# A two-layer graph transformer on eight cores: first weight load moved to the head of its queue, four unit loads held back, every engine's order rewritten

## Chip, cores and metric

The kernel runs on the 8 cores of one Trainium2 chip. Each core has 8 of the 64 graphs (called units here) and all the weights, and no core talks to another. The metric is the device time in microseconds of the slowest core.

## What is computed

Two pre-norm residual layers are applied to `x`, which is 64 x 128 x 256, with one 128 x 128 adjacency matrix `adj`:

```python
h = jnp.maximum(_layernorm(x), 0.0)
# graph attention
h = h @ W;  s1 = h @ a1;  s2 = h @ a2
e = leaky_relu(s1[:, :, None] + s2[:, None, :], 0.2) * adj
x = x + elu(softmax(e) @ h + beta * h)
h = jnp.maximum(_layernorm(x), 0.0)
# attention with 8 heads of 32, masked by adj
q, k, v = h @ w_qkv
o = softmax(where(adj == 0, -inf, q @ k.T * 32**-0.5)) @ v
o = o @ w_proj + b_proj
x = x + o + (layernorm(o) * ln_gamma + ln_beta)
```

## The kernel before

One core does its 8 units in one long program without loops. All engines run lists that were written out by hand, one call a line, and are joined by semaphores; tables at the top of the file (`turns(...)`) hold for each kind of step the place of a unit in its list, so that a waiting engine knows the count to wait for, and on which engine a step stands (`Z_POOL`, `Z_DVE`, `V_ACT` and so on). The bank tables (`Z_BANK`, `HW_BANK` and so on) say which of the eight PSUM banks a result goes to.

A unit goes through these stages, with the line of the call in the kernel before:

- Its 128 KB of `x` are loaded. SP's queue carries units 0 and 1 one by one (`load_x_unit`, L271) and units 2 and 3, then 4 and 5, as pairs (`load_x_pair`, L274). ScalarE's queue carries in this order `a` (L683), `W` (256 KB, L684), `adj`, `beta`, units 6 and 7, and `w_qkv` (768 KB, L688). SP goes on with `w_proj` when `w_qkv` is there.
- VectorE takes statistics (`layer_stats`, L919; `layer_moments`, L925). `centred` makes `z` on GpSimd (L1279) or VectorE (L931), TensorE turns it (`z_turn`, L354), ScalarE copies it with a relu (`h_copy`, L706).
- TensorE turns `W` (`w_turn`, L331) and `a` (`a_turn`, L322). ScalarE copies the turned `W` (`w_t_copy`, L700) and VectorE the turned `a` (`a_copy`, L882). `w_times_a` (L339) makes two more columns of `W`, which VectorE copies into place (`wa_copy`, L887).
- `gat_product` (L360) is h times those columns. For units 0 and 1 it is split into the product without the two columns and `gat_sums`. ScalarE copies the result (`hw_copy`, L719) and adds the scores (`leaky`, L723). VectorE masks them and takes the row maximum (`e0_masked`, L951). Exponent (L729) and scaling (`p0_scale`, L735) are ScalarE's. TensorE turns the matrix (`p0_turn`, L383), VectorE copies it (L969) and `att0` (L387) is the product with it. `h_exp` (L739), `elu_low` (L975) and `elu_high` (L981) end the first layer.
- For the second layer `norm` (L937 on VectorE, L1285 on GpSimd), a turn, `h_high` (L712) and `h_low` (L944) give a pair of parts. `q_product`, `k_product` and `v_product` (L313) are twelve matmuls each for a pair of units, with weights that were split in two parts as well (`wq_high` L692 on ScalarE, `wq_low` L900 on VectorE and L1249 on GpSimd).
- `scores` (L437), `maxima` (L1004), `p_exp` (L761), `p_turn` (L445), a copy (L769 or L1012), `av` (L462), the row sums' inverse spread and turned (`inv_spread` L1296 on GpSimd and L1020 on VectorE; `inv_turn` L473; `inv_copy` L773 or L1024), `normalise` (L1032) and `proj` (L478, L481) are the attention. `x1_beta` (L1291) adds `ln_beta` to the residual on GpSimd.
- The last layer norm: statistics on VectorE, `add_eps` (L1261) and `inverse_std` (L1274) on GpSimd, `centre` (L1037) and `residual` (L1044) on VectorE, `scale_y` (L1302) and `add_residual` (L1307) on GpSimd for units 0 to 6, `result(7)` (L1051) on VectorE for unit 7. SP stores every unit (L294).

`keep_warm(bank, n)` (L487) is n matmuls on zeros, which nobody reads. Five, three, one and two of them stand between the first steps, so that TensorE is not idle there.

```python
            load_x_unit(0)
            load_x_unit(1)
            load_x_pair(1)
            load_x_pair(2)

            sp.wait_ge(wq_loaded, 16)
```

Of the kernel before, what the change touches and what calls it, by code (L numbers as in the profile page):

```python
# [21 lines left out]
def turns(*order):  # L22
# [4 lines left out]
WQ_LOW_POOL = turns(2)  # L27
WQ_LOW_DVE = turns(0, 1)
V_ACT = turns(1, 0, 3)
V_DVE = turns(2)  # L30
Q_ACT = turns(0, 1, 2)
Q_DVE = turns(3)
K_ACT = turns(0, 1, 2)
K_DVE = turns(3)
P_T_ACT = turns((3, 0), (1, 0), (2, 0), (2, 1), (5, 0), (5, 1), (6, 0), (6, 1), (7, 1), (7, 0))
P_T_DVE = turns((0, 0), (0, 1), (1, 1), (3, 1), (4, 1), (4, 0))
INV_T_ACT = turns(1, 3, 0, 2, 5, 7)
INV_T_DVE = turns(4, 6)
POOL_RESULTS = turns(0, 1, 4, 3, 2, 5, 6)
DVE_RESULTS = turns(7)  # L40
INV_REP_POOL = turns(0, 1, 2, 4, 5, 6, 7)
INV_REP_DVE = turns(3)
GAT_PRODUCTS = turns(1, 0, 3, 2, 5, 4, 7, 6)
S2_TURNS = turns(1, 0, 3, 2, 5, 4, 7, 6)
P0_TURNS = turns(1, 0, 3, 2, 5, 4, 7, 6)
ATT0S = turns(1, 0, 3, 2, 4, 5, 7, 6)
Q_PRODUCTS = turns(0, 1, 2, 3)
K_PRODUCTS = turns(0, 1, 2, 3)
SCORES = turns(0, 1, 3, 2, 4, 5, 6, 7)
P_TURNS = turns((0, 0), (0, 1), (1, 0), (3, 0), (1, 1), (3, 1), (2, 0), (4, 1), (5, 0), (2, 1), (4, 0), (5, 1), (6, 0), (6, 1), (7, 1), (7, 0))  # L50
V_PRODUCTS = turns(1, 0, 2, 3)
INV_TURNS = turns(1, 3, 0, 2, 4, 6, 5, 7)
AVS = turns(0, 1, 3, 2, 4, 5, 6, 7)
PROJS = turns(0, 1, 4, 2, 3, 5, 6, 7)
HS = turns(0, 1, 3, 2, 4, 5, 7, 6)
HW_COPIES = turns(1, 0, 3, 2, 5, 4, 7, 6)
LEAKYS = turns(1, 0, 2, 3, 5, 4, 7, 6)
P0_EXPS = turns(1, 0, 2, 3, 5, 4, 6, 7)
P0_SCALES = turns(1, 0, 2, 3, 4, 5, 7, 6)
WQ_HIGHS = turns(0, 1, 2)  # L60
H_EXPS = turns(1, 0, 3, 2, 4, 5, 7, 6)
H_HIGHS = turns(1, 0, 2, 3, 4, 5, 6, 7)
# [49 lines left out]

def gat_transformer(nc, x, adj, gat_w, gat_a, gat_beta, w_qkv, w_proj, b_proj, ln_gamma, ln_beta, out):
# [14 lines left out]
    with ExitStack() as ctx:  # L128
# [116 lines left out]
        p0_ready, p0_turned, p0_t_ready, att0_done = sem("p0_ready"), sem("p0_turned"), sem("p0_t_ready"), sem("att0_done")  # L245
# [22 lines left out]
        def _(sp):  # L268
# [8 lines left out]
            load_x_unit(1)  # L277
            load_x_pair(1)
# [10 lines left out]
            def store(u):  # L289
# [16 lines left out]
        @block.tensor
        def _(pe):
# [1103 lines left out]
```

## Time and profile before

| what | us |
|---|---|
| median of 2 runs | 86.23 (86.01 and 86.45) |
| the profiled execution, device time | 86.67 |
| its span, slowest core (core 0) | 84.9 |
| outside the span in that execution (86.67 - 84.9) | 1.77 |
| spans of the eight cores | 81.6 to 84.9 |
| TensorE / VectorE / ScalarE / GpSimd busy on core 0 | 74.5 / 65.2 / 58.6 / 41.3 |

Each timeline row gives the start and the length in microseconds from the first instruction of the core, then the engine, the line, the operation and its operands. PE is TensorE, PEld its weight loads, DVE VectorE, ACT ScalarE, POOL GpSimd, SPq and ACTq the DMA queues' issuing sides. A float32 matmul other than a turn is one instruction in the program's order and x2 in the profile.

### The profile page before, as it was taken

What the parts mean: (1) busy time and instruction counts of PE and PEld (TensorE: products, weight loads), DVE (VectorE), ACT (ScalarE), POOL (GpSimd) and SP (SyncE); (2) the same over time, 40 slices, a digit from 0 to 9 for tenths busy, and PEclk for the clock granted to TensorE, in tenths of its full rate; (3) what the DMA queues carried; (4) which work ended last, traced back from release to release, by engine and by line L of the source; (5) the groups of instructions that cost most, each with busy time, mean ns of one, the idle gap of its engine ahead of it and who ended that gap; (6) DMA issues with size and microseconds to landing.
All of it is one profiled execution on the core that took longest, in us unless ns stands there. A gap on an engine that the chain in (4) does not pass through costs nothing.

```text
span 84.9 us, 2108 instructions; the slowest of 8 cores (81.6 to 84.9 us)
## 1 busy us (share of the span) xinstructions
PE 74.5 (88%) x655; PEld 59.0 (70%) x656; DVE 65.2 (77%) x298; ACT 58.6 (69%) x223; POOL 41.3 (49%) x88
## 2 busy tenths in 40 slices
PE   4996999998997887899999999999999999999300
PEld 1324798865665874889898879888978788968100
DVE  3343025989999799999896877999999999755960
ACT  0330406799998654999999999799748799971000
POOL 5292009940375397028501009316276067998750
PEclk9999999999999999999999999999999999999995
DMA  0889814470000000000000000000101002011103
GB/s 20 191 221 264 251 74 135 51 62 4 8 4 0 0 0 0 0 0 0 8 0 0 8 0 8 0 0 4 62 0 44 26 0 66 8 62 62 62 0 124
DMA packets 3525, 3.87 MB, mean 46 GB/s; under 512 B 310, under 2 KB 3258, under 8 KB 3514
## 3 DMA queue, kind: packets, MB, share of 16 engines
q1 hardware_dynamic: 2548, 2.36, 11.5%
q10 hardware_dynamic: 966, 1.38, 5.8%
q8 instruction: 5, 0.08, 0.4%
q14 instruction: 6, 0.05, 0.2%
HBM read 2.69 MB, written 1.05 MB: 44 GB/s over the span
## 4 chain that ended last, share of the span: by engine, by line
PE 65%; ACT 9%; DVE 9%; DMA 7%; issue 3%; POOL 2%; ACTq 1%; DVEq 0%
PE bank L313 17%; PE bank L445 7%; PE bank L481 7%; DMA wx<-in_L_gnn_W_dram 7%; PE score L437 6%; PE bank L360 4%; PE bank L462 4%; PE bank L387 3%; ACT hw L719 3%; PE bank L354 2%; DVE e L951 2%; PE bank L478 2%; PE bank L473 2%; DVE z L937 2%; ACT p L729 2%
## 5 line engine op out<-in xcount | busy, mean ns | idle before, releaser
L761 ACT ACTIVATE p<-masked,neg_max 128x128 f32<-128x128 f32 x64 | 24.8, 394 | 0.4 <-DVE neg_max L1004 0.4
L1004 DVE CUSTOM_DVE_ANT_0 masked<-score,mask_add 128x128 f32<-128x128 f32 x64 | 14.3, 285 | 1.0 <-PE score L437 0.8
L761 ACT ACTIVATION_READ_ACCUMULATOR p<-masked,neg_max 128x1 f32 x64 | 12.3, 193 | 0.0
L1274 POOL TENSOR_TENSOR rstd<-var_eps,minus_half 128x1 f32<-128x1 f32 (+1 forms) x18 | 10.9, 608 | 1.4
L1291 POOL TENSOR_TENSOR xs<-x,lnb_m 128x512 f32<-128x512 f32 x4 | 5.1, 1287 | 8.7 <-DVE x L981 8.6
L313 PE MATMUL bank<-h_hi,wq_lo 128*128 128x256 f32 x28 | 8.4, 299 | 0.8 <-DVE h_lo L944 0.8
L360 PE MATMUL bank<-wx,h 128*128 128x258 f32 (+2 forms) x36 | 8.6, 379 | 0.0
L481 PE MATMUL bank<-wp,inv_t 128*128 128x256 f32 x32 | 8.1, 379 | 0.0
L445 PE MATMUL bank<-ident,p 128*128 128x128 f32 x52 | 7.8, 276 | 0.1
L313 PE MATMUL bank<-h_hi,wq_hi 128*128 128x256 f32 x28 | 7.8, 280 | 0.0
L313 PE MATMUL bank<-h_lo,wq_hi 128*128 128x256 f32 x28 | 7.8, 280 | 0.0
L360 PEld LDWEIGHTS bank<-wx,h 128*128 128x128 f32 x36 | 6.6, 206 | 0.9 <-ACT h L706 0.2
L1279 POOL TENSOR_SCALAR z<-xs,moments 128x256 f32<-128x256 f32 x3 | 3.6, 1199 | 7.3 <-DVE moments L925 7.3
L487 PE MATMUL bank<-warm 128*128 128x512 bf16 x13 | 6.1, 591 | 1.2 <-DVE warm L1054 1.2
L1296 POOL COPY inv_rep<-inv_sum 128x256 f32<-128x256 f32 x7 | 2.8, 398 | 8.8 <-DVE inv_sum L1016 8.8
L445 PEld LDWEIGHTS bank<-ident,p 128*128 128x128 f32 x52 | 5.8, 141 | 1.1 <-issue 0.5
L354 PE MATMUL bank<-ident,z 128*128 128x128 f32 x26 | 5.7, 305 | 0.9 <-DVE z L937 0.7
L919 DVE BATCH_NORM_STATS2 stats<-xs 128x6 f32<-128x256 f32 x8 | 3.2, 420 | 4.2 <-DMA xs<-in_x_dram 4.2
L1261 POOL TENSOR_TENSOR var_eps<-moments,eps 128x1 f32<-128x1 f32 (+1 forms) x18 | 3.7, 205 | 5.2 <-DVE moments L925 5.2
L313 PEld LDWEIGHTS bank<-h_hi,wq_lo 128*128 128x128 f32 x28 | 5.3, 189 | 1.3 <-issue 1.2
L481 PEld LDWEIGHTS bank<-wp,inv_t 128*128 128x128 f32 x32 | 5.5, 190 | 0.5
L437 PE MATMUL score<-k,q 32*128 32x128 f32 x128 | 5.8, 296 | 0.0
(141 smaller groups left out, 210.9 us busy)
## 6 DMA issues: line engine op xcount, KB each, us to landing
out_dram<-exp_h SPq DMA_DIRECT2D x8, 128.0 KB, 1.8
wq<-in_L_gnn_w_qkv_dram ACTq DMA_DIRECT2D x1, 768.0 KB, 9.3
xs<-in_x_dram SPq DMA_DIRECT2D x2, 256.0 KB, 6.7
xs<-in_x_dram SPq DMA_DIRECT2D x2, 128.0 KB, 3.1
wx<-in_L_gnn_W_dram ACTq DMA_DIRECT2D x1, 256.0 KB, 5.9
xs<-in_x_dram ACTq DMA_DIRECT2D x1, 256.0 KB, 7.8
wp<-in_L_gnn_w_proj_dram SPq DMA_DIRECT2D x1, 256.0 KB, 2.8
lnb<-in_L_gnn_ln_beta_dram SPq DMA_DIRECT2D x1, 128.0 KB, 4.5
```

The source lines that it names most:

```text
L313: mm = pe.matmul(dst, lhs(i, c), rhs(j, c), start=(n == 0), stop=(n == 3 * C - 1))
L354: mm = pe.transpose(bk[Z_BANK[k][u]][:, c * N:(c + 1) * N], z[u][:, c * P:(c + 1) * P], ident[:, :])
L360: mm = pe.matmul(bk[HW_BANK[u]][:, first:last], h[g][:, c, b * N:(b + 1) * N], wx[:, c, first:last], start=(c == 0), stop=(c == C - 1))
L437: mm = pe.matmul(bk[j][:, c * N:(c + 1) * N], q[g][rows, c, tok], k[g][rows, c, tok], start=True, stop=True)
L445: mm = pe.transpose(dst[:, i, :], p[u % NP][:, s * HC + i, :], ident[:, :])
L481: mm = pe.matmul(dst, o_t[u][:, c * N:(c + 1) * N], wp[:, c, :], start=False, stop=(c == C - 1))
L487: pe.matmul(bk[bank][:, :], warm[:, 0:P], warm[:, :], start=True, stop=True)
L761: ins = act.activation(p[u % NP][:, at, :], masked[u % 2][:, at, :], ACT.Exp, scale=-1.0, bias=neg_max[u][:, s, j, c:c + 1], accum_out=sum ...
L1004: ins = dve.tensor_tensor_reduce(masked[u % 2][:, s * HC + j * C + c, :], src[:, j, c, :], mask_add[:, :], 1.0, HIGHEST, ALU.add, ALU.min, ...
L1261: pool.tensor_tensor(var_eps[k][g][:, cols], moments[k][g][:, cols, 1], eps[:, cols], ALU.add).then_inc(eps_added[k], 1)
L1274: pool.tensor_tensor(rstd[k][g][:, cols], var_eps[k][g][:, cols], minus_half[:, cols], ALU.pow).then_inc(rstd_ready[k], 1)
L1291: pool.tensor_tensor(xs[g][:, :, :], x1[g][:, :, :], lnb_m1[:, :].unsqueeze(1).broadcast_to([P, PAIR, D]), ALU.add).then_inc(x1b_ready, 1)
```

## The change

Nothing in the arithmetic changes. The diff has these parts:

1. On ScalarE's queue `W` is issued ahead of `a`.
2. On SP's queue a wait for `W` stands ahead of the two pair loads.
3. TensorE waits for `W` right after eight warming matmuls, and `w_turn` comes ahead of the first `z_turn` and of `a_turn`.
4. `a_copy` and `wa_copy` go from VectorE to ScalarE.
5. Every engine's list, the banks and the share of the engines are new. `p0_scale` of units 1, 5 and 7 goes from ScalarE to GpSimd, `centred(0)` from GpSimd to VectorE, `wq_low(0)` from VectorE to GpSimd, `norm` 1, 2 and 7 from VectorE to GpSimd (and 0 the other way), four more `inv_spread` and two more `inv_copy` to VectorE, one more v copy to VectorE, and one more copy of turned exponents to ScalarE.
6. At the end `proj(6)` stands ahead of `inv_turn(7)` and `av(7)`, GpSimd's `add_residual(6)` ahead of the last `add_eps`, and `store(7)` is issued by ScalarE.

```diff
-WQ_LOW_POOL = turns(2)
-WQ_LOW_DVE = turns(0, 1)
+P0_POOL = turns(1, 5, 7)
+P0_ACT = turns(0, 2, 3, 4, 6)
+WQ_LOW_POOL = turns(0, 2)
+WQ_LOW_DVE = turns(1)
...
             load_x_unit(0)
             load_x_unit(1)
+
+            sp.wait_ge(w_loaded, 16)
             load_x_pair(1)
             load_x_pair(2)
...
             def p0_turn(u):
-                pe.wait_ge(p0_ready, P0_SCALES[u])
+                if u in P0_POOL:
+                    pe.wait_ge(p0_pool, P0_POOL[u])
+                else:
+                    pe.wait_ge(p0_act, P0_ACT[u])
...
+            act.dma_start(wx[:, :, 0:D], gat_w.rearrange("(c p) f -> p c f", p=P)).then_inc(w_loaded, 16)
             act.dma_start(a_sb[:, :], gat_a.rearrange("(i d) a -> i (d a)", i=2)).then_inc(a_loaded, 16)
-            act.dma_start(wx[:, :, 0:D], gat_w.rearrange("(c p) f -> p c f", p=P)).then_inc(w_loaded, 16)
...
+            def a_copy():
+                act.wait_ge(a_turned, 1)
+                act.activation(a_t[:, :, :], bk[WA_BANK][:, 0:2 * C].rearrange("p (c i) -> p c i", i=2), ACT.Copy).then_inc(a_t_ready, 1)
...
+            store(7)
...
+            def p0_scale(u):
+                g, b = of(u)
+                pool.wait_ge(inv0_ready, INVERSES_0[u])
+                pool.tensor_scalar(p0[u][:, :], p0[u][:, :], inv_sum0[g][:, b:b + 1], 1.0, ALU.mult, ALU.mult).then_inc(p0_pool, 1)
```

TensorE's first matmuls before, up to the product for unit 1 (`wx` is `W` with its two extra columns, `w_t` the turned `W`, `a_t` the turned `a`):

```order
L487 MATMUL bank<-warm 128x512 x5
L322 MATMUL bank<-ident,a_sb 128x2 x2
L487 MATMUL bank<-warm 128x512 x3
L354 MATMUL bank<-ident,z 128x128 x2
L487 MATMUL bank<-warm 128x512
L331 MATMUL bank<-ident,wx 128x128 x4
L487 MATMUL bank<-warm 128x512 x2
L354 MATMUL bank<-ident,z 128x128 x2
L360 MATMUL bank<-wx,h 128x256 x2
L339 MATMUL bank<-a_t,w_t 128x2 x4
```

And the same stretch now:

```order
L492 MATMUL bank<-warm 128x512 x8
L333 MATMUL bank<-ident,wx 128x128 x4
L492 MATMUL bank<-warm 128x512
L356 MATMUL bank<-ident,z 128x128 x2
L492 MATMUL bank<-warm 128x512
L324 MATMUL bank<-ident,a_sb 128x2 x2
L492 MATMUL bank<-warm 128x512 x2
L356 MATMUL bank<-ident,z 128x128 x2
L341 MATMUL bank<-a_t,w_t 128x2 x4
L362 MATMUL bank<-wx,h 128x256 x2
```

The turn of `W` moved from the sixth place to the second, the turn of `a` from the second to the sixth, and `w_times_a` is ahead of the first product.

VectorE before, from the first pair's statistics to the first masked scores (`e_1`):

```order
L919 BN_STATS stats_1<-xs 128x6 x2
L887 COPY wx<-bank 128x2x2
L891 TENSOR_SCALAR mask_add<-adj_sb 128x128
L925 BN_AGGR moments_1<-stats_1 128x2 x2
L931 TENSOR_SCALAR z<-xs,moments_1 128x256
L919 BN_STATS stats_2<-xs 128x6 x2
L925 BN_AGGR moments_2<-stats_2 128x2 x2
L951 ISA e_1,max_0<-e_1,adj_sb 128x128
```

And now (`e_0` is the first):

```order
L935 BN_STATS stats_1<-xs 128x6 x2
L941 BN_AGGR moments_1<-stats_1 128x2 x2
L947 TENSOR_SCALAR z<-xs,moments_1 128x256 x2
L935 BN_STATS stats_2<-xs 128x6 x2
L941 BN_AGGR moments_2<-stats_2 128x2 x2
L947 TENSOR_SCALAR z<-xs,moments_2 128x256
L967 ISA e_0,max_0<-e_0,adj_sb 128x128
```

The copy of the two columns and the mask are gone from here, and two more `centred` stand ahead of the first masked scores, which are still behind the statistics of the second pair (`stats_2`, units 4 and 5).

GpSimd's last six instructions before, for units 6 and 7 (`exp_h` is the output tile, `z` the residual):

```order
L1261 TENSOR_TENSOR var_eps_3<-moments_3,eps 128x1
L1274 TENSOR_TENSOR rstd_3<-var_eps_3,minus_half 128x1
L1302 TENSOR_TENSOR exp_h<-exp_h,rstd_3 128x256
L1261 TENSOR_TENSOR var_eps_3<-moments_3,eps 128x1
L1274 TENSOR_TENSOR rstd_3<-var_eps_3,minus_half 128x1
L1307 TENSOR_TENSOR exp_h<-exp_h,z 128x256
```

And now:

```order
L1279 TENSOR_TENSOR var_eps_3<-moments_3,eps 128x1
L1292 TENSOR_TENSOR rstd_3<-var_eps_3,minus_half 128x1
L1325 TENSOR_TENSOR exp_h<-exp_h,rstd_3 128x256
L1330 TENSOR_TENSOR exp_h<-exp_h,z 128x256
L1279 TENSOR_TENSOR var_eps_3<-moments_3,eps 128x1
L1292 TENSOR_TENSOR rstd_3<-var_eps_3,minus_half 128x1
```

The addition of unit 6's residual no longer stands behind unit 7's inverse deviation.

## Rows read from the trace of the kernel before

**Rows 1.** Spans and granted clock by core, two of eight cores.

```profile
core 0: 84.9 us, clock 0.987
core 1: 81.6 us, clock 0.990
```

**Rows 2.** Timelines of cores 0 and 1, VectorE: the first masked scores.

```profile
14.99 0.50 DVE L951 CUSTOM_DVE_ANT_0 e<-e,adj_sb 128x128 f32<-128x128 f32 x1 [1.14 <-ACT e L723]
...
11.74 0.48 DVE L951 CUSTOM_DVE_ANT_0 e<-e,adj_sb 128x128 f32<-128x128 f32 x1 [1.14 <-ACT e L723]
```

**Rows 3.** Chain of core 0 (start, length, what), first pieces.

```profile
1.30 5.91 DMA wx<-in_L_gnn_W_dram
...
8.37 0.85 PE bank L487 x2
```

**Rows 4.** Chain of core 1, from the turn of W.

```profile
6.04 0.44 PE bank L331 x4
6.48 0.43 PE bank L487 x2
...
7.13 0.86 PE bank L360 x4
7.99 0.79 PE bank L339 x8
8.78 1.77 PE bank L360 x12
```

**Rows 5.** Timeline of core 1: statistics of the first pair, first copies of products.

```profile
7.01 0.75 DVE L919 BATCH_NORM_STATS2 stats<-xs 128x6 f32<-128x256 f32 x2 [2.01 <-DMA xs<-in_x_dram]
...
10.12 0.93 ACT L719 ACTIVATE hw<-bank,rstd 128x258 f32<-128x258 f32 x2 [2.58 <-PE bank L360]
```

**Rows 6.** DMA issues: KB, median us to landing; cores 0 and 1.

```profile
xs<-in_x_dram SPq DMA_DIRECT2D x2, 256.0 KB, 6.7
...
wx<-in_L_gnn_W_dram ACTq DMA_DIRECT2D x1, 256.0 KB, 3.2
```

**Rows 7.** Windows, core 0: busy PE, PEld, DVE, ACT, POOL; clock, DMA, GB/s.

```profile
0.00:4.70 4.70, 3.52 (x10) 1.15 (x10) 1.35 (x6) 1.18 (x1) 2.13 (x14) 1.00 0.50 115
0.00:12.00 12.00, 9.87 (x34) 5.46 (x35) 3.06 (x11) 2.65 (x4) 4.21 (x18) 1.00 0.67 180
33.20:78.30 45.10, 44.70 (x509) 38.40 (x510) 40.10 (x210) 39.51 (x166) 21.20 (x43) 1.00 0.05 17
```

**Rows 8.** Timeline of core 0, VectorE beside GpSimd.

```profile
25.43 1.28 POOL L1249 TENSOR_TENSOR wq_lo<-wq,wq_hi 128x512 fp32r<-128x512 f32 x1
26.13 0.72 DVE L951 CUSTOM_DVE_ANT_0 e<-e,adj_sb 128x128 f32<-128x128 f32 x1
26.78 0.28 DVE L951 CUSTOM_DVE_ANT_0 e<-e,adj_sb 128x128 f32<-128x128 f32 x1
30.34 1.92 DVE L937 TENSOR_SCALAR z<-x,neg_mean,rstd 128x256 f32<-128x256 f32 x2
30.84 2.55 POOL L1291 TENSOR_TENSOR xs<-x,lnb_m 128x512 f32<-128x512 f32 x2
32.19 1.35 DVE L951 CUSTOM_DVE_ANT_0 e<-e,adj_sb 128x128 f32<-128x128 f32 x1
```

**Rows 9.** Groups by line, core 0 (busy us, mean ns): `inv_spread` on VectorE.

```profile
L1020 DVE COPY inv_rep<-inv_sum 128x256 f32<-128x256 f32 x1 | 0.3, 294 | 0.0
```

**Rows 10.** Timeline of core 0, the end.

```profile
77.11 0.42 DVE L1032 TENSOR_TENSOR inv_t<-bank,inv_t 128x256 f32<-128x256 f32 x1
...
80.21 0.48 DVE L1037 SCALAR_TENSOR_TENSOR exp_h<-bank,moments,gamma 128x256 f32<-128x256 f32 x1
81.24 0.72 POOL L1307 TENSOR_TENSOR exp_h<-exp_h,z 128x256 f32<-128x256 f32 x1
81.31 0.93 DVE L1051 SCALAR_TENSOR_TENSOR exp_h<-exp_h,rstd,z 128x256 f32<-128x256 f32 x1 [0.28 <-POOL rstd L1274]
82.27 0.81 SPq L294 DMA_DIRECT2D out_dram<-exp_h  x2
```

More of the change, by code:

```diff
@@ new lines @@
+RESIDUALS = turns(0, 1, 2, 3, 4, 5, 6, 7)
+CENTRES = turns(0, 1, 2, 3, 4, 5, 6, 7)
+NEG_MEANS = {0: 1, 1: 2, 2: 3, 3: 3, 4: 4, 5: 4, 6: 5, 7: 5}
+X1_BETAS = turns(1, 3, 0, 2)
+Y_SCALES = turns(0, 1, 2, 3, 4, 5, 6)
+Z_POOL = [turns(5, 7),
+          turns(1, 2, 5, 4, 6, 7)]
+Z_DVE = [turns(0, 1, 3, 2, 4, 6),
+         turns(0, 3)]
+Z_TURNS = [turns(0, 1, 3, 2, 5, 4, 6, 7),
+           turns(0, 1, 3, 2, 5, 4, 7, 6)]
+STATS = [turns(0, 1, 2, 3, 4, 5, 7, 6),
+         turns(0, 1, 2, 3, 4, 5, 7, 6),
+         turns(0, 1, 2, 3, 4, 5, 6, 7)]
@@ new lines, in _ @@
+            scores(3)
+            pe.wait_ge(inv_t_dve, INV_T_DVE[0])
+            p_turn(1, 1)
+            pe.wait_ge(k_act, K_ACT[2])
+            z_turn(1, 6)
+            pe.wait_ge(p_t_dve, P_T_DVE[1, 0])
+            av(0)
+            v_product(2)
+            wait_qk(2)
+            pe.wait_ge(max_ready, MAXIMA[3, 1])
+            scores(5)
+            pe.wait_ge(h_hi_ready, H_HIGHS[6])
+            pe.wait_ge(h_lo_ready, H_LOWS[6])
+            p_turn(2, 0)
+            wait_h1(3)
+            q_product(3)
@@ L640, in _ @@
[L640 to L656 removed]
+            pe.wait_ge(p_t_act, P_T_ACT[3, 1])
@@ L657, in _ @@
+            proj(2)
+            pe.wait_ge(p_t_act, P_T_ACT[5, 0])
+            inv_turn(4)
+            av(3)
+            p_turn(5, 1)
+            wait_qk(3)
+            pe.wait_ge(y_ready, CENTRES[1])
+            scores(6)
+            pe.wait_ge(y_ready, CENTRES[2])
+            p_turn(4, 1)
+            pe.wait_ge(o_t_ready, NORMALISED[3])
+            proj(3)
+            pe.wait_ge(p_t_act, P_T_ACT[4, 1])
+            inv_turn(5)
+            av(4)
             pe.wait_ge(max_ready, MAXIMA[6, 0])
@@ L1057, in _ @@
             layer_stats(0, 0)
-            a_copy()
             layer_moments(0, 0)
+            centred(0)
             layer_stats(0, 1)
@@ L1084, in _ @@
-            inverse_0(0)
-            centred(5)
-            dve.wait_ge(beta_ready, 1)
             p0_t_copy(1)
-            wq_low(0)
-            p0_t_copy(0)
+            elu_low(0)
+            e0_masked(2)
+            elu_high(0)
+            negate_max_0(2, 3)
+            layer_stats(1, 0)
+            wq_low(1)
+            layer_moments(1, 0)
             elu_low(1)
-            e0_masked(2)
-            e0_masked(3)
-            negate_max_0(2, 3)
-            wq_low(1)
+            inverse_0(2, 3)
@@ L1155, in _ @@
+            layer_moments(1, 6, 7)
+            h_low(5)
+            h_low(4)
+            v_copy(1)
+            maxima(1, 0)
+            maxima(1, 1)
+            inverse(0)
+            p_t_copy(0, 0)
             maxima(2, 1)
             maxima(2, 0)
+            h_low(7)
+            inv_copy(0)
+            p_t_copy(1, 0)
+            maxima(3, 0)
+            maxima(3, 1)
+            normalise(0)
+            p_t_copy(1, 1)
+            h_low(6)
+            inverse(1)
+            inv_spread(1)
@@ L1348, in _ @@
             norm(6)
+            norm(7)
+            x1_beta(0)
+            inv_spread(0)
+            x1_beta(2)
             inv_spread(2)
@@ L1353, in _ @@
             add_residual(0)
-            inv_spread(4)
             add_eps(2, 1)
@@ L1357, in _ @@
             scale_y(1)
+            add_eps(2, 2)
+            inverse_std(2, 2)
+            inv_spread(5)
             add_residual(1)
-            inv_spread(5)
+            scale_y(2)
+            add_residual(2)
+            add_eps(2, 3)
+            inverse_std(2, 3)
+            scale_y(3)
+            add_residual(3)
             add_eps(2, 4)
```

769 lines of the change are left out of this document (352 added, 417 removed).

## The prediction

> **What bounds the kernel now.** I read the spans of the cores first. They differ by 3.3 us on equal work: 84.9 on core 0 and 81.6 on core 1 [rows 1]. The timelines say where that comes from. VectorE's first masked scores start at 14.99 on core 0 and at 11.74 on core 1 [rows 2]. What follows takes 84.9 - 14.99 = 69.9 us on the one and 81.6 - 11.74 = 69.9 on the other. So the kernel is a head whose length differs from core to core, and a body of 69.9 us that doesn't. The slowest core's head is the metric's.
>
> The chain of core 0 begins with the load of `W`, issued at 1.30 and there at 7.21 [rows 3]. On core 1 the same load took 3.2 us, so it was there at about 4.5 [rows 6]. The reader is also to see a second loss in these chains: two warming matmuls of 512 columns take 0.85 on core 0 after that wait and 0.43 on core 1 [rows 3, 4]. 0.43 for one is 1.2 GHz and 0.21 is 2.4 GHz, although the window's clock column says 1.00 [rows 7]. TensorE had been idle waiting for `W` on core 0, and works at the lower level when it comes.
>
> The window over the body comes last. From 33.2 to 78.3 TensorE is busy for 44.7 of 45.1 us, VectorE for 40.1 and ScalarE for 39.5 [rows 7]. There TensorE sets the pace and VectorE has 5 us to spare. Time saved ahead of the body is kept if the body stays as dense.
>
> **The head: W's landing.** `W` is now issued at 0.72 (the first issue on this queue was `a`'s; `W` at 1.30 stood behind it), and only units 0 and 1 are issued beside it. Those three loads are 4 x 128 KB, 0.52 MB. Core 0 moved 4.7 x 115 = 0.54 MB in its first 4.7 us [rows 7], so at that rate `W` is there at about 4.7. Bounds: 4.0 (core 1's 3.2 us from the earlier issue, 0.72 + 3.2, and a little) and 6.6 (core 0's 5.91 from 0.72, which holds if the held-back loads were not what delayed it). I take 4.7, since bytes and rate agree, and let the slowest core be 0.4 later.
>
> **The head: TensorE's and ScalarE's chain.** Eight warming matmuls of 0.43 at the lower level cover 1.18 to 4.6, so TensorE hardly idles for `W`. Then, with the durations of core 1's chain [rows 4]: the turn of `W` 0.44, or 0.88 if still at the lower level (I take 0.85), to 5.55; one warming matmul at the lower level 0.43; then a turn of z (two turns of 128 columns, half of the four of `W`: 0.22), a warming matmul 0.21, the turn of `a` about 0.3 (an estimate: its two small turns are dearer than their columns, between 0.1 and 0.4), two warming matmuls 0.43, a turn 0.22, together 1.8, to 7.4. `w_times_a` 0.79, to 8.2. The product of unit 0 0.86, a warming matmul 0.21, the product of unit 1 0.86, to 10.1. `gat_sums(0)` is half of what 1.77 holds beyond a product, (1.77 - 0.86) / 2 = 0.45, to 10.6. From the first `hw_copy` to the first masked scores core 1 needed 11.74 - 10.12 = 1.6 [rows 2, 5], and ScalarE's next four steps are of the same kinds. That gives 12.2.
>
> `a_copy` and `wa_copy` on ScalarE stand where it waits for TensorE anyway, so I cost them at nothing. Without that cover they are two small copies, each below the 0.46 of an `hw_copy` [rows 5]; I allow 0 to 0.9.
>
> **The head: the wait on SP.** Behind the new wait stand both pair loads, then `w_proj` and the rest, which waited for `w_qkv` in any case. The pairs were issued from 1.65 on and landed 6.7 later by the median [rows 6]; they are now issued from 4.75 on, 3.1 later. VectorE waits for them: the statistics of units 2 to 5 stand ahead of the first masked scores. The bounds: all input up to `w_qkv` is 2.16 MB, which is 12 x 180, so before all of it was there by 12.0 [rows 7]. If the DMA engines stay fed, the last of it is no later now, and the second pair, issued last, lands at 10.5 to 11.5. If a pair still needs 6.7 to 7.0 from its issue at 5.2, it is 12.2. I take 11.0, nearer to the row of bytes. Behind it VectorE has two statistics, 0.75 [rows 5], and two aggregations and one `centred`, estimated at 0.55 since the heavier `norm` takes 0.5 [rows 8]: 1.3. So the masked scores can start at 12.3. ScalarE's side said 12.2; the later one holds, 12.3, and with 0.7 for the slowest core (0.4 of `W`, and the lower clock for a little longer) 13.0. Against 14.99 that is **-2.0**. The bounds are 11.9 (-3.1) and 14.9 (0).
>
> By the Trainium skill, DMA: Bandwidth & Descriptors, section Queues, rings and completion order, each DMA engine goes round between its queues packet by packet. By that rule the pairs share with `w_qkv` half and half from about 6.6 on, and the second lands near 10.8; the sum would be the same within 0.2.
>
> **The body.** TensorE's work is the same, but for three warming matmuls in place of five behind the first masked scores (0.4). The longer part of the middle, before 33.2, is a chain over ScalarE and VectorE, and there the trace shows something that the new order moves. A masking step takes 0.28 alone, but 0.72 beside GpSimd's `wq_low`, and 1.35 beside `x1_beta`. Of two `norm` in 1.92 the first is done in the 0.5 before `x1_beta` starts at 30.84, so the second takes 1.4. Each of the three slow ones ends within 0.15 of GpSimd's instruction (`x1_beta` is two of 1.28) [rows 8]. That is 0.44 + 0.9 + 1.07 = 2.4 us. Now `norm(2)` is GpSimd's and `x1_beta` comes after `norm` 4 and 5, so up to 2.0 of it goes. But `wq_low(0)` joins `wq_low(2)` on GpSimd, 2 x 1.28, next to masking steps and `elu_low` on VectorE: up to 2.6 comes. VectorE also gets more in the dense part: four `inv_spread` at 0.29 [rows 9] and two `inv_copy` at about 0.42, the time of a `normalise` of that size [rows 10], 2.0 us, about levelled by ScalarE's relief elsewhere; it has 5 us to spare, so I cost it at nothing. `v_product(0)`, twelve matmuls, moves ahead of `scores(0)`, out of the dense part into one with holes, which can bring up to 1.4. I take **-0.4** for the body, bounds -3 and +4.
>
> **The end.** `result(7)` took 0.93 beside `add_residual(6)`; `centre`, the same kind of instruction, took 0.48 [rows 10]. With the residual ahead of it, -0.45. The last two stores were issued one after the other in 0.81 [rows 10]; now one is left, -0.4. Against that, TensorE had `proj(6)` between `av(7)` and `proj(7)`, and now waits for `normalise(7)`: 0.42 [rows 10] and two hand-overs, estimated at 0.07 each, less the bias matmul it does meanwhile (0.12), +0.4. Sum **-0.4**, bounds -1.0 and +0.4.
>
> **The sum.** 86.67 - 2.0 - 0.4 - 0.4 = 83.9 device time, with the 1.77 outside the span unchanged. The profiled execution is 0.4 above the median of 86.23; its late `W` is part of the gain, and in the other runs the slowest core's `W` was presumably a little earlier, but the new head's length doesn't depend on that. So 83.9 stands, 2.7% below the median. A measurement here tells about 2% from no change: 84.5 and 87.95 are the marks.
>
> **Rivals.** (1) The held-back pairs take the place of `W`. For it: they are issued 3.1 us later and 6.7 was the median to landing. Against it: core 1 had the first pair at 7.0 [rows 5] and started the masked scores only at 11.7. The second pair lands at 12.2, the masked scores start at 13.5, on the slowest core at 14.2: 86.67 - 0.8 - 0.4 = 85.5. (2) The change doesn't do what it says: `W` is late on the slowest core for a reason other than SP's loads (the eight cores load at once, and `adj`, units 6 and 7 and `w_qkv` still follow right behind it). It lands at 6.5, TensorE idles from 4.6 and works at the lower level for some us after: the head is about 14.8, 86.67 - 0.2 - 0.4 = 86.1. (3) Slower: VectorE loses to GpSimd in the middle. The two `wq_low` in a row (2.56) hold masking and `elu_low` steps, q's first product waits for the first of them, every `inv_spread` on VectorE is a copy within SBUF that may wait for a GpSimd instruction of 0.6 to 1.3 (four at 0.6 are 2.4), and 2.0 of new work comes with it: 2.6 + 2.4 + 2.0 = 7 at worst, of which 5 us of slack hide 2. 86.67 - 2.0 - 0.4 + 5.0 = 89.3, and from +3.7 on it is over the mark. Against it: the same list takes `norm` and `x1_beta` apart, worth up to 2.0.
>
> The Trainium skill, SBUF — State Buffer, section Who interferes with whom, states the lock behind this: a DVE instruction with two SBUF inputs or in a two-port mode and a GpSimd instruction exclude each other for a whole instruction. By that rule `elu_low`, masking and `inv_spread` all may wait, which is rival 3's list; rows 8 show it for masking and `norm`, and none of the rows shows it for `elu_low`.
>
> **How the numbers follow.** Forecast 0.56, (1) 0.20, (2) 0.12, (3) 0.12. The forecast's own range is 82.3 to 85.2. Faster by over 2%: 0.56 x 0.9 + 0.20 x 0.3 + 0.12 x 0.2 = 0.59. Slower by over 2%: about 0.10, nearly all from (3). Within 2%: 0.31. The range that holds 8 in 10 goes from 82.2 to 86.7: below it is a body that also fills its holes, above it most of (3).
>
> **What would show it.** Right: `W` there by 5.2 on every core, eight spans within 1.5 us of each other, the first masked scores at 12 to 13, the second pair by 11.5, `result(7)` under 0.6. Wrong: the first masked scores waiting for the load of `x` beyond 13.5; warming matmuls at 0.43 after the turn of `W`; masking or `elu_low` steps over 1 us beside GpSimd's `wq_low`; TensorE with holes after `scores(0)`. A body longer than 69.9 us would refute the middle, a head over 14 the first step.

## The result, and the profile after

| | before | after |
|---|---|---|
| median, same chip | 86.36 us (10 runs) | 87.31 us (11 runs, 86.27 to 88.18) |
| ratio | | 1.013, 95% interval 1.007 to 1.019 |
| profiled execution: device time, slowest span | 86.67, 84.9 | 86.27, 84.5 |

Some of these runs showed one die at a lower clock and are left out of the ratio. Forecast was 83.9, faster; the kernel became about 1.3% slower. The profiled execution of after is the fastest of its eleven, and that of before stood above its median, so the two spans must not be compared as they stand; the stretches inside them can be.

Spans and granted clock of after, beside [rows 1]:

```profile
core 0: 81.3 us, clock 0.992
...
core 5: 84.5 us, clock 0.969
...
core 7: 82.2 us, clock 0.988
```

Cores 1, 2, 3, 4 and 6 have 0.968 to 0.974; before had 0.978 to 0.990 on all eight. In the ten other executions of after the slowest core stood at 0.951 to 0.956. A lower clock is something new, and the chain of core 5, the slowest, says what surrounds it (start, length, what; beside [rows 3, 4]):

```profile
0.73 3.82 DMA wx<-in_L_gnn_W_dram
...
4.57 7.69 DMA xs<-in_x_dram
...
12.28 0.76 DVE stats L935 x2
...
13.78 0.71 PE bank L356 x4
...
15.62 0.43 PE bank L492
16.05 2.66 PE bank L362 x8
```

`W` is there at 4.55. The load of the first held-back pair is issued at 4.57, as soon as SyncE sees `W`, and takes 7.69. From there the chain is VectorE's and then TensorE's. The timeline of VectorE on core 5 shows the work between that pair and the first masked scores (L967; beside [rows 2, 5]):

```profile
12.28 0.75 DVE L935 BATCH_NORM_STATS2 stats<-xs 128x6 f32<-128x256 f32 x2 [6.38 <-DMA xs<-in_x_dram]
13.06 0.25 DVE L941 BATCH_NORM_AGGREGATE moments<-stats 128x2 f32<-128x6 f32 x2
13.35 0.65 DVE L947 TENSOR_SCALAR z<-xs,moments 128x256 f32<-128x256 f32 x2
13.92 0.74 DVE L935 BATCH_NORM_STATS2 stats<-xs 128x6 f32<-128x256 f32 x2
14.70 0.25 DVE L941 BATCH_NORM_AGGREGATE moments<-stats 128x2 f32<-128x6 f32 x2
14.98 0.35 DVE L947 TENSOR_SCALAR z<-xs,moments 128x256 f32<-128x256 f32 x1
15.27 0.29 DVE L967 CUSTOM_DVE_ANT_0 e<-e,adj_sb 128x128 f32<-128x128 f32 x1
```

Two things are to be seen. The first pair, not the second, is what VectorE waits for (6.38 us; the second pair's statistics follow at 13.92 without a wait). And 3.0 us of VectorE's own work stand between its landing and the masked scores. On all eight cores the pair came at 10.4 to 12.3 (before 7.0 to 7.8) and the masked scores 3.0 us behind it, at 13.4 to 15.3.

TensorE meanwhile ran out of work. Its timeline on cores 5, 0, 7 and 3, in this order, where it next gets a matmul (in brackets the idle time before it and who ended it):

```profile
13.78 0.71 PE L356 MATMUL bank<-ident,z 128*128 128x128 f32 x4 [3.29 <-DVE z L947]
...
11.95 0.71 PE L356 MATMUL bank<-ident,z 128*128 128x128 f32 x4 [1.41 <-DVE z L947]
...
12.84 0.71 PE L356 MATMUL bank<-ident,z 128*128 128x128 f32 x4 [2.19 <-DVE z L947]
...
12.51 0.71 PE L356 MATMUL bank<-ident,z 128*128 128x128 f32 x4 [1.15 <-DVE z L947]
```

And windows of cores 5 and 0, core 5 first (busy PE, PEld, DVE, ACT, POOL; granted clock, DMA share, GB/s):

```profile
14.00:15.00 1.00, 1.00 (x7) 0.67 (x5) 0.93 (x5) 0.64 (x2) 0.36 (x1) 0.68 0.85 126
15.00:16.00 1.00, 1.00 (x5) 0.83 (x5) 1.00 (x6) 0.72 (x4) 0.95 (x1) 0.50 1.33 74
...
17.00:18.00 1.00, 1.00 (x4) 0.78 (x4) 0.25 (x2) 0.19 (x1) 1.00 (x2) 0.61 1.07 83
...
15.00:16.00 1.00, 0.94 (x8) 0.62 (x6) 0.49 (x4) 0.95 (x5) 1.00 (x2) 1.00 0.00 0
```

After 3.29 idle us core 5 worked for over 3 us at half the full clock, 1.2 GHz (a warming matmul in it takes 0.43, as in the chain above); after 1.41 idle us core 0 stayed at 2.4 GHz. The length of the hole alone does not sort the cores: core 7 stayed at a granted clock of 1.00 after 2.19 idle us, and core 3 stood at 0.50 from 14 to 16 after 1.15. Split at the first masked scores and at the first `scores`:

| stretch | before, all cores | after, cores 0 and 7 | after, the six others |
|---|---|---|---|
| start to first masked scores | 11.7 to 15.0 | 13.4, 14.3 | 14.0 to 15.3 |
| masked scores to `scores(0)` | 18.1 | 17.5 | 18.7 to 18.9 |
| `scores(0)` to the end | 51.7 to 52.0 | 50.4 | 50.4 to 50.5 |
| body (the last two) | 69.8 to 70.1 | 67.9 | 69.2 to 69.3 |

So the new orders gave 2.0 us in the body. 1.4 of that went on six of eight cores with the clock, and the head, which was to shrink by 2, grew: its mean over the cores went from 12.9 to 14.4, and the latest from 15.0 to 15.3. The end of the body on core 5, beside [rows 10]:

```profile
80.22 0.43 DVE L935 BATCH_NORM_STATS2 stats<-bank 128x6 f32<-128x256 f32 x1 [0.95 <-PE bank L486]
80.69 0.18 DVE L941 BATCH_NORM_AGGREGATE moments<-stats 128x2 f32<-128x6 f32 x1
...
80.95 0.19 POOL L1279 TENSOR_TENSOR var_eps<-moments,eps 128x1 f32<-128x1 f32 x1
...
81.31 0.41 DVE L1060 TENSOR_TENSOR z<-bank,xs 128x256 f32<-128x256 f32 x1
81.81 0.48 DVE L1067 SCALAR_TENSOR_TENSOR exp_h<-exp_h,rstd,z 128x256 f32<-128x256 f32 x1
82.33 0.37 ACTq L800 DMA_DIRECT2D out_dram<-exp_h  x1
```

`result(7)` takes 0.48 (0.93 before) and starts 1.59 behind the start of the last statistics. The last issue takes 0.37 (two in 0.81 before). Before, the last statistics started at 79.34 on core 0, and `result(7)` 1.97 behind them:

```profile
79.34 0.42 DVE L919 BATCH_NORM_STATS2 stats<-bank 128x6 f32<-128x256 f32 x1
```

### The profile page after: what moved, and what is told of

It is laid out like the page before. It is cut to its first block, busy times and chain, and to the rows that moved or that the text cites. A ratio compares the mean times of both kernels' runs of the same rounds, so it can differ in the third digit from the quotient of the medians.

```text
span 84.5 us, 2113 instructions; the slowest of 8 cores (81.3 to 84.5 us)
## 1 busy us (share of the span) xinstructions
PE 73.7 (87%) x656; PEld 59.2 (70%) x656; DVE 64.4 (76%) x300; ACT 58.1 (69%) x220; POOL 43.0 (51%) x89
## 4 chain that ended last, share of the span: by engine, by line
PE 54%; DVE 24%; DMA 14%; issue 4%; POOLq 1%; ACT 0%; POOL 0%; DVEq 0%
PE bank L315 14%; DMA xs<-in_x_dram 9%; PE bank L450 8%; DVE masked L1020 5%; PE bank L362 5%; PE score L442 5%; DMA wx<-in_L_gnn_W_dram 5%; PE bank L486 4%; DVE stats L935 3%; PE bank L356 3%; PE bank L392 3%; PE bank L467 3%; DVE x L991 2%; DVE x L997 2%; DVE moments L941 1%
## 5 line engine op out<-in xcount | busy, mean ns | idle before, releaser
L1020 DVE CUSTOM_DVE_ANT_0 masked<-score,mask_add 128x128 f32<-128x128 f32 x64 | 14.2, 286 | 0.9 <-PE score L442 0.8
L315 PE MATMUL bank<-h_hi,wq_lo 128*128 128x256 f32 x32 | 9.6, 299 | 0.5 <-DVE h_lo L960 0.5
L450 PE MATMUL bank<-ident,p 128*128 128x128 f32 x64 | 9.4, 280 | 0.0
L315 PE MATMUL bank<-h_hi,wq_hi 128*128 128x256 f32 x32 | 9.0, 280 | 0.0
L315 PE MATMUL bank<-h_lo,wq_hi 128*128 128x256 f32 x32 | 9.0, 280 | 0.0
L450 PEld LDWEIGHTS bank<-ident,p 128*128 128x128 f32 x64 | 6.9, 140 | 1.5 <-issue 0.6
L789 ACT ACTIVATE p_t<-bank 128x512 f32<-128x512 f32 x11 | 6.3, 592 | 2.0 <-PE bank L450 2.0
L356 PEld LDWEIGHTS bank<-ident,z 128*128 128x128 f32 x30 | 3.7, 140 | 4.5 <-DVE z L947 3.4
L315 PEld LDWEIGHTS bank<-h_lo,wq_hi 128*128 128x128 f32 x32 | 6.0, 189 | 0.0
L315 PEld LDWEIGHTS bank<-h_hi,wq_hi 128*128 128x128 f32 x32 | 6.0, 188 | 0.0
L1314 POOL COPY inv_rep<-inv_sum 128x256 f32<-128x256 f32 x3 | 1.2, 397 | 9.3 <-DVE inv_sum L1032 9.3
```

Source lines behind the costliest of these rows:

```text
L315: mm = pe.matmul(dst, lhs(i, c), rhs(j, c), start=(n == 0), stop=(n == 3 * C - 1))
L356: mm = pe.transpose(bk[Z_BANK[k][u]][:, c * N:(c + 1) * N], z[u][:, c * P:(c + 1) * P], ident[:, :])
L450: mm = pe.transpose(dst[:, i, :], p[u % NP][:, s * HC + i, :], ident[:, :])
L789: act.activation(p_t[u % NP][:, s * HC:(s + 1) * HC, :], heads(bk[PT_BANK[u, s]])[:, :, :], ACT.Copy).then_inc(p_t_act, 1)
L1020: ins = dve.tensor_tensor_reduce(masked[u % 2][:, s * HC + j * C + c, :], src[:, j, c, :], mask_add[:, :], 1.0, HIGHEST, ALU.add, ALU.min, ...
```

## The experiments

Twelve kernels. B and E are built on the kernel before, C and D on the changed kernel, and A on it too; the others are A with one more edit. "Masked scores" are the first ones, over the eight cores; "body" is from there to the end.

**A: the wait alone taken out.**

```diff
             load_x_unit(1)
-            sp.wait_ge(w_loaded, 16)
             load_x_pair(1)
```

> The changed kernel without the wait for W ahead of the two pair loads. Theory (the held-back pairs are what came late): the first pair's statistics start at 7 to 8.5 instead of 10.4 to 12.3, TensorE has no hole of over 1 us ahead of the turns of units 3 and 2, the granted clock stays at 0.98 or more on all cores, the body from the first masked scores is 67.9 us on every core, and the slowest span is 80 to 82; device time 82 to 84, ratio to before 0.95 to 0.97. W may land up to 1.5 us later than 4.5. Rival (the new orders are what costs): span 84 or more, ratio 1.00 or above.

Measured: 82.36 us against 85.87, ratio 0.959 (0.952 to 0.966). `W` there at 3.6 to 5.0, as early as with the wait but for 0.4. The first pair at 6.9 to 8.6, masked scores at 11.6 to 13.2, body 67.8 to 68.0 on every core, clock 0.981 and up. Without the wait the change is worth 4%; with it the ratio was 1.013, so the wait costs 1.013 - 0.959 = 5.4% of the time before, some 4.6 us. On core 5 the masked scores no longer follow from the pair; they wait for ScalarE:

```profile
8.22 0.76 DVE L933 BATCH_NORM_STATS2 stats<-xs 128x6 f32<-128x256 f32 x2 [2.81 <-DMA xs<-in_x_dram]
...
12.75 0.29 DVE L965 CUSTOM_DVE_ANT_0 e<-e,adj_sb 128x128 f32<-128x128 f32 x1 [1.48 <-ACT e L741]
```

**B: the wait alone put into the kernel before.**

```diff
             load_x_unit(1)
+            sp.wait_ge(w_loaded, 16)
             load_x_pair(1)
```

> The kernel before with nothing added but the wait for W ahead of the two pair loads; W is still second in its queue. Theory: W lands at 4.5 to 5.5 on every core, the first pair 7 us behind its issue, at 11 to 13, the first masked scores at 14.5 to 16.5 on every core, the clock falls on most cores; slowest span 85 to 88, ratio 1.01 to 1.04. Rival (the wait is harmless, the orders cost): ratio 0.97 to 1.00, as W is no longer late on the slowest core.

Measured: 89.91, ratio 1.045 (1.037 to 1.052). The first pair at 11.0 to 12.0, masked scores at 14.1 to 16.1. The wait costs nearly 4 us here too, with none of the new orders, and somewhat more than I had expected. In the profiled execution most of it is not in the head. The slowest core, core 4, starts its masked scores at 15.1, hardly later than core 0 before (14.99), but its body takes 73.0 instead of 69.9. TensorE was idle for 2.11 there, and worked at half of the full clock from 14 to beyond 20:

```profile
14.00:15.00 1.00, 0.96 (x5) 0.64 (x4) 0.39 (x3) 0.96 (x3) 0.92 (x3) 0.50 0.84 43
```

Cores 1, 2 and 6, whose clock did not fall, have 70.0 in the body.

**C: the wait kept, `w_qkv` moved behind the pairs.** This asks why a pair takes 7 us from its issue.

```diff
             load_x_pair(2)
+            sp.dma_start(wq[:, :, :], w_qkv.rearrange("(c p) f -> p c f", p=P)).then_inc(wq_loaded, 16)
...
-            act.dma_start(wq[:, :, :], w_qkv.rearrange("(c p) f -> p c f", p=P)).then_inc(wq_loaded, 16)
```

> The changed kernel, wait kept, but the 768 KB of w_qkv issued on SP's queue behind the two pairs instead of on ScalarE's. Theory (the pairs share the DMA engines with w_qkv, which is in flight when they are issued): the first pair lands 3 to 4.5 us after its issue, at 7.5 to 9, the clock stays up, the body is 67.9 or up to 1 more if w_qkv (at 12 to 14 instead of 11 to 12) is now waited for; ratio 0.95 to 0.98. Rival (a pair needs 7 us from its issue whatever is in flight): first pair at 11 again, ratio 1.00 to 1.02.

Measured: 82.47, ratio 0.959 (0.953 to 0.965). The loads of core 5 (KB each, median us from issue to landing), after first, then C:

```profile
wq<-in_L_gnn_w_qkv_dram ACTq DMA_DIRECT2D x1, 768.0 KB, 8.4
xs<-in_x_dram SPq DMA_DIRECT2D x2, 256.0 KB, 7.8
```

```profile
wq<-in_L_gnn_w_qkv_dram SPq DMA_DIRECT2D x1, 768.0 KB, 7.0
xs<-in_x_dram SPq DMA_DIRECT2D x2, 256.0 KB, 5.1
```

With `w_qkv` out of the other queue the pairs came at 7.4 to 9.0, still issued only when `W` was there, and all of the loss was gone. So waiting costs next to nothing in itself; it costs because ScalarE's queue had 768 KB of `w_qkv` under way when the pairs joined. What each queue moved on core 5 from 4.7 to 7.6 says how (packets, MB, share of the 16 DMA engines; q1 is SyncE's queue, q10 ScalarE's), after first, then C:

```profile
q10 hardware_dynamic: 289, 0.43, 91.2%
```

```profile
q1 hardware_dynamic: 334, 0.33, 43.9%
q10 hardware_dynamic: 247, 0.22, 25.0%
```

In after SyncE's queue moved nothing in that time, though both pairs had been issued by 5.0. On the other seven cores it moved 17 packets at most in the same window, and 295 to 503 in C. The first pair then landed 0.7 to 0.8 us behind `w_qkv` on every core (core 5: 11.5 and 12.25). So the pairs did not share with `w_qkv` from the start; they stood behind most of it. Why their packets started so late no run here shows. By the Trainium skill, DMA: Bandwidth & Descriptors, section Queues, rings and completion order, each DMA engine takes packets in turn from the queues that it has work for. The prediction had the second pair at 10.8 by that rule; on core 5 even the first was there only at 12.25, and the window above shows no turns being taken.

**D: the wait kept, TensorE's hole filled** with fourteen warming matmuls, to separate the clock from the delay.

```diff
             gat_sums(1)
+            keep_warm(4, 14)
             z_turn(0, 3)
```

> The changed kernel with 14 more warming matmuls (14 x 0.21 = 3.0 us) between the sums of unit 1 and the turn of unit 3, where TensorE waits for the pairs. Theory (the idle time in the hole drops the clock, which costs 1.4 us in the body): no core at 0.97, body 67.9 on all cores, the slowest span shorter by 1.0 to 1.4, 83.1 to 83.5; cores with an early pair lose up to 1 us, which is not the slowest. Ratio to before 0.99 to 1.00 against 1.013. Rival (the 1.4 us are the late statistics' own cost and not the clock's): span as the changed kernel's or longer.

Measured: 85.35, ratio 0.994 (0.991 to 0.996). The body was 67.8 to 68.0 on all eight cores, which is 1.4 less than on six cores of after. A window of core 5 shows the granted clock at full where it had been 0.50:

```profile
15.00:16.00 1.00, 1.00 (x6) 0.86 (x6) 1.00 (x6) 0.73 (x4) 1.00 (x2) 1.00 0.85 139
```

The matmuls themselves (3.18 us of them) were in the way of the masked scores, 14.6 to 15.7, so this is a probe and no remedy. It sizes the clock's part at 1.4 us in the profiled executions; by the ratios, 0.994 against 1.013, it is 1.6 us in spite of the later head. The other executions of after had the lower clocks (0.951 to 0.956 on the slowest core), so in them the part was presumably larger than in the profiled one.

**E: `W` issued first in the kernel before; no wait, no new order.**

```diff
+            act.dma_start(wx[:, :, 0:D], gat_w.rearrange("(c p) f -> p c f", p=P)).then_inc(w_loaded, 16)
             act.dma_start(a_sb[:, :], gat_a.rearrange("(i d) a -> i (d a)", i=2)).then_inc(a_loaded, 16)
-            act.dma_start(wx[:, :, 0:D], gat_w.rearrange("(c p) f -> p c f", p=P)).then_inc(w_loaded, 16)
```

> The kernel before with W issued first in ScalarE's queue and a second; nothing else. Theory (moving W ahead is the useful DMA part of the change): W lands at 3.6 to 5.0 us on every core, as it did in the runs with W first, the first pair's statistics stay at 7.0 to 8.6, the slowest first masked scores come at 12 to 13 instead of 15.0, the stretch from them to the end stays at 69.9, ratio 0.97 to 0.985. Rival (the order of the two loads decides nothing, W lands with whatever else is in flight): W at 4.5 to 7 us on some cores as before, ratio 0.995 to 1.005.

**F: A with `a` issued ahead of `W` again** (the edit of E turned round), so that the new orders stand alone.

> The changed kernel without SyncE's wait and with a issued ahead of W again, so that the loads are issued as before and only the new orders, and ScalarE's copies of the W a columns, are left. Theory (the new orders are worth about 2.0 us, the W load about 2): W lands at 4.5 to 7 us, the first masked scores at 11.7 to 15, the stretch from there to the end 67.9, ratio 0.97 to 0.985. Rival (the shorter body came from the way the loads lie and not from the orders): body 69.5 or more, ratio 0.99 to 1.0.

For E, F, G and I the comparison gave no interval; medians and extremes stand against 86.06 (84.45 to 86.33) of the kernel before on the same chip. E: 86.89 (86.79 to 87.51). F: 88.83 (87.86 to 89.62). Both expectations fell: the time did not drop in either, although in E `W` was there at 3.6 to 4.9, and in F the body was 67.8 to 68.0, as forecast. The chains show where it went, E's core 7 first, then F's core 2:

```profile
1.22 3.96 DMA a_sb<-in_L_gnn_a_dram
...
5.21 0.38 PE bank L322 x2
...
7.18 0.69 PE bank L354 x2
...
8.29 0.85 PE bank L331 x4
9.14 0.85 PE bank L487 x2
```

```profile
1.32 6.95 DMA wx<-in_L_gnn_W_dram
...
8.32 1.12 PE bank L331 x4
...
13.91 1.91 PE bank L360 x4
```

In E TensorE's list still begins with the turn of `a` (L322), a load of 2 KB that now stands second and is there at 5.18. TensorE is idle until then:

```profile
5.21 0.37 PE L322 MATMUL bank<-ident,a_sb 2*128 2x2 f32 x2 [1.73 <-DMA a_sb<-in_L_gnn_a_dram]
```

The turn of `W` (L331) stays behind it and behind the turn of z, which waits for GpSimd. The early `W` waits 3.5 us for its turn, and TensorE works at the lower level meanwhile (0.85 for four turns, against 0.44 in [rows 4]). The four cores with such a hole (1.3 to 1.7 us; cores 1, 3, 5 and 7) are those with the latest masked scores, 14.0 to 15.8 against 12.0 to 13.7. In F TensorE begins with the turn of `W`, which now arrives at 5.0 to 8.3 and drags everything. The lower level lasts to about 17 on that core (four products in 1.91 at 13.91, against 0.86 in [rows 4]); masked scores at 12.1 to 19.7. So the load order and TensorE's order are one edit in two places: alone the one loses 0.8 us and the other 2.8, and together (A) they gain 3.5, with the slowest head at 13.2. F and A hold the other new lists as well, so TensorE's order by itself was not measured.

**G: the end back in the old order, but for VectorE's `normalise(7)` and `residual(6)`**, on A; and **H: with those two as well**, so all of the old end.

```diff
-            proj(6)
...
             av(7)
+            proj(6)
...
+            store(7)
             store(6)
...
+            residual(7)
             layer_moments(2, 7)
             centre(7)
-            residual(7)
             result(7)
...
             inverse_std(2, 7)
+            add_residual(6)
```

```diff
+            normalise(7)
             layer_stats(2, 6)
-            residual(6)
             layer_moments(2, 6)
-            normalise(7)
...
             centre(7)
+            residual(6)
             result(7)
```

> The changed kernel without SyncE's wait (the run at 82.36 us, 0.959) with the end in the order of before: the second last output projection behind the last attention product, the second last residual sum last on GpSimd, both last stores on SyncE with the last one ahead, the last residual sum ahead of the last moments on VectorE. Theory (the tail gave 1.3 us of the 2.0): the stretch from the first masked scores to the end is 69.0 to 69.4 instead of 67.9, ratio 0.970 to 0.975. Rival (the tail's 1.3 us came from work ahead of it, the first attention product's place among them): body 67.9 to 68.3, ratio 0.958 to 0.964.

> The run with the old end (85.62 us) moved only TensorE's, SyncE's and GpSimd's part back and left the normalisation of unit 7 on VectorE behind the statistics of unit 6, which then waited for the late projection of unit 6. Here VectorE's end is in the old order too: the normalisation of 7 ahead of the statistics of 6, the residual of 6 behind the last centring. Theory (of the 3.0 us that run lost, 1.9 was that crossing, and the old end in itself costs 1.1 to 1.3): from scores(0) to the end 51.4 to 51.9 instead of 50.45, about 83.6 us. Rival (the output projection of 6 behind the last attention product costs 2 us in any order of VectorE): 53 or more, 85.4 us or more.

G: 85.62 (85.37 to 85.67), `scores(0)` to the end 53.4 to 53.8. I had expected at most 1.5 more and got 3.0; my edit had crossed two lists. VectorE's `normalise(7)` still stood behind the statistics of unit 6, whose projection now came after the attention product of unit 7, and TensorE waited for it:

```profile
76.93 0.38 PE L482 MATMUL bank<-bias_parts,pick 128*128 128x256 f32 x1 [1.24 <-DVE inv_t L1046]
```

H undoes that: 84.41, ratio 0.981 (0.978 to 0.985), `scores(0)` to the end 52.1 to 52.5 against 50.4 to 50.5 in A. That lies between the two expectations: the old end costs 1.9. From the start of the last statistics to the end it takes 5.5 to 5.9 in H and 4.3 in A, so 1.3 to 1.6 comes there, and 0.4 ahead of it, where H has the old order around the projection of unit 6.

**I: `w_qkv` behind the pairs and no wait.** The lines of A and C together.

> The changed kernel without SyncE's wait, W first, and w_qkv issued by SyncE behind all the x pairs instead of by ScalarE behind W. Theory (the loads in the order of their use, none held back): W lands at 3.6 to 5 us, the first pair's statistics at 6.5 to 8.0, the first masked scores at 11.5 to 12.5 on every core, body 67.9, ratio 0.950 to 0.960. Rival (w_qkv now lands too late and TensorE waits for it before the first projection): the first masked scores as early, but the body longer by 0.5 to 1.5 us, ratio 0.965 to 0.98.

Measured: 82.63 (82.33 to 82.67), masked scores at 11.4 to 13.1, body 67.8 to 68.1. Within its spread it is A: with no wait, the place of `w_qkv` decides nothing. Nothing tried here is better than A.

**J: the first v product behind `scores(0)`**, on A.

```diff
-            v_product(0)
             wait_qk(0)
             scores(0)
+            v_product(0)
```

> The changed kernel without SyncE's wait, with the first v product behind the first attention scores instead of ahead of them. Theory (v's place ahead is worth something since it fills holes there): the stretch from the first masked scores to scores(0) gets shorter by 0.7 to 1.4, the one from scores(0) to the end longer by 1.0 to 1.6, in sum +0.2 to +0.6. Rival (its place decides nothing): the body stays within 0.1 of 67.9 and the time within 0.2 of 82.4.

Measured: 84.21, ratio 0.979 (0.975 to 0.983). Masked scores to `scores(0)` 16.9 instead of 17.4, the rest 52.5 to 52.6 instead of 50.5: body +1.5. The direction was right and the size three times too small. Ahead of `scores(0)` the twelve matmuls cost 0.5, behind them 2.0.

**K: `wq_low(0)` on VectorE again**, on A.

```diff
-WQ_LOW_POOL = turns(0, 2)
-WQ_LOW_DVE = turns(1)
+WQ_LOW_POOL = turns(2)
+WQ_LOW_DVE = turns(1, 0)
...
             e0_masked(4)
+            wq_low(0)
```

> The changed kernel without SyncE's wait, with the low part of the first third of w_qkv (wq_low(0)) on VectorE again, behind the masked scores of unit 4, instead of on GpSimd. Theory (its move to GpSimd gave VectorE 0.7 us on the chain ahead of scores(0)): from the first masked scores to scores(0) 17.9 to 18.2 instead of 17.4, about 82.9 to 83.2 us. Rival (the move was neutral or cost something beside VectorE's steps): 17.1 to 17.5, time within 0.2 of 82.4.

Measured: 86.39, ratio 1.006 (1.003 to 1.008), body 71.4 to 72.7: 3.5 to 4.8 worse, far outside what I gave it. Core 7, VectorE and then TensorE:

```profile
20.41 0.69 DVE L914 TENSOR_TENSOR wq_lo<-wq,wq_hi 128x512 fp32r<-128x512 f32 x1 [1.52 <-ACT wq_hi L701]
21.02 0.42 DVE L995 SCALAR_TENSOR_TENSOR x<-bank,x 128x256 f32<-128x256 f32 x1
...
21.49 0.61 PE L490 MATMUL bank<-warm 128*128 128x512 bf16 x1 [2.10 <-DVE x L995]
```

The step is 0.69, but where I put it VectorE first waits 1.52 for ScalarE's `wq_high(0)`, and with it the sum that TensorE waits for. TensorE is idle for 2.10, and the granted clock is 0.50 from 21 to 27. It fell on all eight cores. It says what a wait costs in VectorE's list at this place, and not what the best place on VectorE would have given; the value of the move to GpSimd stays open.

**L: the two small copies on VectorE again**, on A (`a_copy` behind `centred(1)`, `wa_copy` behind the statistics of unit 3).

> The changed kernel without SyncE's wait, with the two small copies for the a columns of W (a transposed, W times a) on VectorE again. Theory (ScalarE was idle there and the copies cost nothing on it): no gain from moving them back; VectorE's second copy holds the moments of units 2 and 3 back until W times a is there, so the first masked scores come 0 to 0.5 later, time 82.3 to 82.9. Rival (ScalarE's copies stood on the chain): the first masked scores 0.3 or more earlier, time 82.0 or less.

Measured: 82.80, ratio 0.960 (0.955 to 0.966), masked scores at 11.7 to 13.1. No difference from A.

## Why the prediction was wrong, step by step

**`W` at 4.7, there by 5.2 everywhere: right, its cause half wrong.** 3.6 to 4.6. But A has 3.6 to 5.0 with all loads at once: holding the pairs back gave `W` at most 0.4 us. What made it early was its place ahead of `a` (F, which differs from A in that alone: 5.0 to 8.3).

**TensorE's and ScalarE's chain to 12.2: right.** It could not be seen in after, where the pair ended last. In A, where it shows, the masked scores start at 11.6 to 13.2, against 12.3 and 13.0 for the slowest. The copies on ScalarE cost nothing (L).

**"The wait on SP": the step that failed.** I looked at the second pair, bounded it by the bytes (all input there by 12.0), took 11.0 and put 1.3 us of VectorE's work behind it. It was the first pair that came late, 10.4 to 12.3, and behind it stand 3.0 us of VectorE's work in a fixed order, which is a head of 13.4 to 15.3 whatever the second pair does. The bytes gave a time for the last load (the second pair was there at 11.1 to 13.0) and none for the first one: a load that is issued last stands behind what the other queue has under way, and here that was `w_qkv` (C). Rival 1 named the mechanism with the right sign of the shift and priced it at 14.2 for the slowest core; it was 15.3. Of the two ways between which I chose, the time from issue to landing was the right one, and it applied to the first pair as well (7.69 on core 5).

**A term that was missing: TensorE's clock.** The late pair left TensorE idle for 3.3 us, and the lower clock behind that cost 1.4 us of the profiled execution on six cores (D). I had weighed the clock only for a late `W`.

**The body, -0.4: right in sign and near in size at the full clock.** The prediction has the end as a term of its own, so its body ends at the last statistics. Up to there it took 64.3 before (18.1 and 46.2) and takes 63.6 in A (17.4 and 46.2): -0.7. With the clock it is +0.6 in after on six cores. What makes it up is only partly known. The first v product's place is worth 1.5 (J; I had named up to 1.4 and counted little of it), and the whole new end 1.9 (H). These two add up to more than the 2.0 that body and end gained together; the rest of the new orders then costs about 1.4, unless the parts don't add, which no run here separates. Rival 3 did not occur: the steps of GpSimd and VectorE missed each other. No masking step took over 0.5 in after, while one took 1.35 on every core before ([rows 8] for core 0). On core 0 `elu_low` starts as the second `wq_low` ends:

```profile
27.12 1.29 POOL L1267 TENSOR_TENSOR wq_lo<-wq,wq_hi 128x512 fp32r<-128x512 f32 x1 [1.31 <-ACT wq_hi L703]
28.50 0.42 DVE L991 SCALAR_TENSOR_TENSOR x<-exp_h,xs 128x256 f32<-128x256 f32 x1
35.04 2.54 POOL L1309 TENSOR_TENSOR xs<-x,lnb_m 128x512 f32<-128x512 f32 x2
35.29 1.13 DVE L907 TENSOR_SCALAR mask_add<-adj_sb 128x128 f32<-128x128 f32 x1
```

The price of an encounter is still there: `mask`, 0.22 before, takes 1.13 beside `x1_beta`, on all eight cores. By the Trainium skill, SBUF — State Buffer, section Who interferes with whom, a VectorE instruction in a two-port mode waits for the whole of a GpSimd instruction that has the shared ports. That row agrees, if `mask` runs in such a mode, which the profile does not show: `mask` ends at 36.42, just behind the first of the two `x1_beta` (half of 2.54 from 35.04). Whether `elu_low` would have been held as well, no run shows.

**The end, forecast -0.4, measured -1.3: two terms right, one with the wrong sign, one missing.** From the start of the last statistics to the end it took 5.5 before and takes 4.3 in after. `result(7)` -0.45 and the stores -0.4 came as forecast. Missing was `residual(7)`, which moved behind the last moments and lets GpSimd start 0.4 earlier. The projection of unit 6 ahead of the last attention product was to cost 0.4 and gives 0.4 among the new lists (H): TensorE does wait 0.55 before the last projection, but the whole step ends earlier.

For the slowest core that makes: head +0.3 in place of -2.0, the clock +1.3 in place of nothing, body -0.7 and end -1.3 in place of -0.4 each. Its span went from 84.9 to 84.5.

## What to carry to other kernels

Before holding loads back, ask what else will be under way when they are issued; here it was the late starter that paid, and its first piece counts, with all the work that stands behind it in the consumer's list. Change a load order and the order of the engine that consumes the loads together, and measure them together: each alone was a loss here. A wait that opens a hole in TensorE's work is to be priced with the clock behind it: 1.4 us in after, and up to 3.1 in B.

## What the runs showed of the hardware

The granted clock fell to 0.50 after idle times of 3.29 us (after, core 5), 2.10 us (K, core 7), 2.11 us (B, core 4) and 1.15 us (after, core 3), and stayed at 1.00 after 1.41 us and 2.19 us (after, cores 0 and 7). So no length of idle time in these runs divides the two.

In F, core 2, TensorE ran at the lower level from its first matmul (the eight warming ones took 3.59) and for some 9 us more behind a hole of 3.55 us (0.43 for 512 columns), with the clock column at 1.00. So the column does not show every such stretch, and the length of a known matmul does.

The two 256 KB pairs of core 5 took 7.8 us by the median from their issue beside `w_qkv` and 5.1 ahead of it. For at least 2.9 us of the 7.8 their queue moved nothing, while the other queue had 91% of the time of the 16 DMA engines (C).
